# Fractal stage: the running extremes read x from DRAM a second time, in 32 pieces per sample through a four-slot ring, and the statistics of x move to other units

### What does this kernel compute?

```python
def _gn(v, G=16, eps=1e-5):
    B_, H_, W_, C_ = v.shape
    g = v.reshape(B_, H_, W_, G, C_ // G)
    m = jnp.mean(g, axis=(1, 2, 4), keepdims=True)
    s = jnp.var(g, axis=(1, 2, 4), keepdims=True)
    return ((g - m) / jnp.sqrt(s + eps)).reshape(v.shape)

def _L0_conv_ref(x, gamma, beta, moving_mean, moving_var):
    x = sample_min_max_scaling(x)              # (x - mn) / (mx - mn + 1e-7), mn and mx per sample
    measures = jnp.stack([box_sum(x, r) for r in SCALES], axis=-1)   # boxes of side 2, 4, 8, 16
    log_measures = jnp.log(measures + EPS_K)
    mean_lm = jnp.mean(log_measures, axis=-1, keepdims=True)
    num = jnp.sum((log_measures - mean_lm) * dls, axis=-1)
    den = jnp.sum(dls ** 2)
    alphas = num / den
    return (alphas - moving_mean) / jnp.sqrt(moving_var + BN_EPS) * gamma + beta

x = x + _L0_conv_ref(_gn(x), ...)
x = x + _L1_conv_ref(_gn(x), ...)
...
```

### What does the change do?

`extremes_of_x` takes the running maxima and minima from a ring `XS` of four slots. The GpSimd engine issues 32 loads per sample into it, each 112 rows x 14 columns x 32 channels (448 floats a row), from the same x in DRAM, as `maxed` counts the ring's slots free. Pieces are compared in units 0 to 4, 10 and 11 (`MAXED`), four or five a unit, and the 32 `bn_stats` (`moments_of_x`) stand in units 5 to 9 (`COUNTED`), six or seven a unit. `fold` has one level less and moves from unit 10 to unit 12. The store of each row tile is issued as soon as that tile is put back. The buffer `ab2` is held in the later passes only.

```diff
--- before.py
+++ after.py
@@ -220,10 +220,15 @@
         par4 = z.sb("par4", [P, 4, C])
         alp = z.sb("alp", [P, 2, C])
         mv = z.sb("mv", [P, 4, C])
-        run = z.sb("run", [P, 2, YQ * C])
-        MM = z.sb("MM", [P, 2, C])
-        mx = z.sb("mx", [P, 2, C])
-        nm = z.sb("nm", [P, 2])
+        R = H // 2
+        YS = 14
+        PIECES = 2 * W // YS
+        SLOTS = 4
+        XS = z.sb("XS", [R, SLOTS, YS * C])
+        run = z.sb("run", [R, 2, YS * C])
+        MM = z.sb("MM", [R, 2, C])
+        mx = z.sb("mx", [R, 2, C])
+        nm = z.sb("nm", [R, 2])
         ext = z.sb("ext", [2, 3])
         rng = z.sb("rng", [P, 4])
         credit = z.sb("credit", [1, 2])
@@ -234,14 +239,17 @@
         total = z.sb("total", [P, 2, T, G])
         spread = z.sb("spread", [P, 2, T, G])
         COUNT = 2 * W
+        MAXED = (0, 4, 9, 14, 18, 22, 22, 22, 22, 22, 22, 27, 31)
+        COUNTED = (0, 0, 0, 0, 0, 0, 6, 12, 19, 26, 32)
         PS = z.ps("PS", [P, 8, 512])
         STX, ST1 = PS[:, 7, 256:512], PS[:, 7, 0:256]
 
         names = ("const_in", "xs_ready", "h_ready", "m_ready", "ln_done", "t_ready",
                  "z_ready", "x1_ready", "x_back", "spread_done", "zps_ready", "zev_done", "modes_ready", "modes_out", "modes_stored",
                  "coef_ready", "sx_in", "sx_out", "s1_in", "s1_out", "root_in", "root_out",
-                 "dve_step", "setup")
+                 "dve_step", "setup", "maxed")
         sem = {n: z.sem(n) for n in names}
+        piece_in = [z.sem(f"piece_in{k}") for k in range(SLOTS)]
         x_in = [[z.sem(f"x_in{k}{t}") for t in range(T)] for k in range(2)]
         x1_stored = [z.sem(f"x1_stored{t}") for t in range(T)]
         block = z.enter_context(nc.Block())
@@ -280,8 +288,8 @@
                 sp.dma_start(X[:, s.par, t], d["x"][s.e, ROW0[t]:ROW0[t] + P]).then_inc(x_in[s.par][t], 16)
 
             def finish(s, following):
-                after(sp, sem["x_back"], U(s, UN))
                 for t in range(T):
+                    after(sp, sem["x_back"], U(s, UN - T + t + 1))
                     r0 = t * (H // 2)
                     sp.dma_start(d["x1"][s.e, r0:r0 + H // 2], X[ONCE[t], s.par, t])\
                       .then_inc(x1_stored[t], 16)
@@ -325,10 +333,25 @@
             pool.wait_ge(sem["root_in"], 1)
             pool.tensor_tensor(mv[:, 1], mv[:, 0], half[:], ALU.pow).then_inc(sem["root_out"], 1)
 
+            def pieces(e, first, end):
+                for k in range(first, end):
+                    t, q = divmod(k, PIECES // 2)
+                    if k < SLOTS:
+                        after(pool, sem["maxed"], e * (2 * PIECES - 2) + (2 * (k - SLOTS) + 2))
+                    else:
+                        after(pool, sem["maxed"], e * (2 * PIECES - 2) + 2 * max(k - SLOTS, 1))
+                    pool.dma_start(XS[:, k % SLOTS], d["x"][e, t * R:t * R + R, q * YS:q * YS + YS, :]
+                                   .rearrange("r y c -> r (y c)")).then_inc(piece_in[k % SLOTS], 16)
+
+            AHEAD = MAXED[5] + SLOTS + 1
+            pieces(0, 0, PIECES)
             root(sx, 2)
+            pieces(1, 0, PIECES)
             root(sx, 3)
             with pool.Fori(0, B - 2) as i:
+                pieces(i + 2, 0, AHEAD)
                 root(s1, i * 2 + 4)
+                pieces(i + 2, AHEAD, PIECES)
                 root(sx, i * 2 + 5)
             root(s1, 2 * B)
             root(s1, 2 * B + 1)
@@ -496,7 +519,7 @@
                         sx.pe_variance(pe, STX, once, lambda s: s, sem["sx_out"])
                     if nxt and u == 12:
                         after(pe, sem["sx_in"], nxt.e * 4 + 3)
-                        pe.matmul(STX[0:2, 64:64 + P], nm[:], ident[:], start=True, stop=True)\
+                        pe.matmul(STX[0:2, 64:64 + R], nm[:], ident[0:R, 0:R], start=True, stop=True)\
                           .then_inc(sem["sx_out"], 1)
                     if nxt and u == 13:
                         after(pe, sem["sx_in"], nxt.e * 4 + 4)
@@ -587,43 +610,45 @@
                                              .to_broadcast([P, T * G, 2]), scale, None, ALU.mult)
                 last.then_inc(sem["s1_in"], 1)
 
-            def stats_of_x(s, k):
-                t, cg = divmod(k, NCG)
-                if cg == 0:
+            def moments_of_x(s, i):
+                t, g = divmod(i, G)
+                if g == 0:
                     after(dve, x_in[s.par][t], s.use * 16 + 16)
-                now = X[:, s.par, t, cg * YQ:cg * YQ + YQ, :].rearrange("p y c -> p (y c)")
-                if k > 0:
+                last = dve.bn_stats(sx.bn[:, t, g, :], X[:, s.par, t, :, 2 * g:2 * g + 2])
+                if i == T * G - 1:
+                    last.then_inc(sem["sx_in"], 1)
+
+            def extremes_of_x(s, k):
+                done = s.e * (2 * PIECES - 2)
+                for p in (0, 1) if k == 1 else (k,):
+                    after(dve, piece_in[p % SLOTS], s.e * (16 * PIECES // SLOTS) + (p // SLOTS * 16 + 16))
+                for j, op in enumerate((ALU.max, ALU.min)):
                     if k > 1:
-                        steps.settle()
-                    first = X[:, s.par, 0, 0:YQ, :].rearrange("p y c -> p (y c)")
-                    for j, op in enumerate((ALU.max, ALU.min)):
-                        steps.done(dve.tensor_tensor(run[:, j], first if k == 1 else run[:, j], now, op))
-                for g in (2 * cg, 2 * cg + 1):
-                    last = dve.bn_stats(sx.bn[:, t, g, :], X[:, s.par, t, :, 2 * g:2 * g + 2])
-                if k == 2 * NCG - 1:
-                    last.then_inc(sem["sx_in"], 1)
-
-            def fold():
-
+                        after(dve, sem["maxed"], done + (2 * k - 3 + j))
+                    dve.tensor_tensor(run[:, j], XS[:, 0] if k == 1 else run[:, j], XS[:, k % SLOTS], op)\
+                       .then_inc(sem["maxed"], 1)
+
+            def fold(s):
                 ops = (ALU.max, ALU.min)
-                for n in (14, 7):
-                    steps.settle()
-                    for j in range(2):
-                        steps.done(dve.tensor_tensor(run[:, j, 0:n * C], run[:, j, 0:n * C],
-                                                     run[:, j, n * C:2 * n * C], ops[j]))
+                n = YS // 2
+                after(dve, sem["maxed"], s.e * (2 * PIECES - 2) + (2 * PIECES - 2))
+                for j in range(2):
+                    steps.done(dve.tensor_tensor(run[:, j, 0:n * C], run[:, j, 0:n * C],
+                                                 run[:, j, n * C:2 * n * C], ops[j]))
                 steps.settle()
                 for j in range(2):
-                    steps.done(dve.tensor_reduce(MM[:, j], run[:, j, 0:7 * C].rearrange("p (y c) -> p c y", c=C),
+                    steps.done(dve.tensor_reduce(MM[:, j], run[:, j, 0:n * C].rearrange("p (y c) -> p c y", c=C),
                                                  axis=AX.X, op=ops[j]))
+                steps.settle()
 
             def extremes(s):
 
-                steps.done(dve.tensor_tensor(mx[:, 0], MM[:, 0], sx.row(0), ALU.mult))
-                steps.done(dve.scalar_tensor_tensor(out=mx[:, 1], in0=MM[:, 1], scalar=-1.0, in1=sx.row(0),
+                steps.done(dve.tensor_tensor(mx[:, 0], MM[:, 0], sx.row(0)[0:R], ALU.mult))
+                steps.done(dve.scalar_tensor_tensor(out=mx[:, 1], in0=MM[:, 1], scalar=-1.0, in1=sx.row(0)[0:R],
                                                     op0=ALU.mult, op1=ALU.mult))
                 steps.settle()
-                steps.done(dve.tensor_tensor(mx[:, 0], mx[:, 0], sx.row(1), ALU.add))
-                steps.done(dve.tensor_tensor(mx[:, 1], mx[:, 1], sx.row(1), ALU.subtract))
+                steps.done(dve.tensor_tensor(mx[:, 0], mx[:, 0], sx.row(1)[0:R], ALU.add))
+                steps.done(dve.tensor_tensor(mx[:, 1], mx[:, 1], sx.row(1)[0:R], ALU.subtract))
                 steps.settle()
                 dve.tensor_reduce(nm[:], mx[:], axis=AX.X, op=ALU.max).then_inc(sem["sx_in"], 1)
 
@@ -649,7 +674,7 @@
                         sx.dve_deviations(dve, steps, STX, sem["sx_in"])
                     if nxt and u == 13:
                         after(dve, sem["sx_out"], nxt.e * 4 + 3)
-                        steps.done(dve.tensor_reduce(ext[:, 0:1], STX[0:2, 64:64 + P], axis=AX.X, op=ALU.max))
+                        steps.done(dve.tensor_reduce(ext[:, 0:1], STX[0:2, 64:64 + R], axis=AX.X, op=ALU.max))
                         steps.settle()
                         dve.tensor_scalar(ext[:, 1:3], ident[0:2, 0:2], ext[:, 0:1], None, ALU.mult)\
                            .then_inc(sem["sx_in"], 1)
@@ -660,9 +685,8 @@
                                 sums(cur, u + 1, level)
                         elif nxt:
                             sums(nxt, 0, level)
-                    if nxt and u == 10:
-                        fold()
                     if nxt and u == 12:
+                        fold(nxt)
```

(18 more changed lines are left out.)

### What does the profiler show before the change?

How to read it: one execution, slowest core, us unless ns; L and a number is a source line. 1 busy time by engine, 2 the same in 40 slices (tenths; PEclk the granted TensorE clock), 3 DMA queues, 4 the chain that set the end, 5 groups by cost and what they waited for, 6 DMA issues and landing times. The chain is left out here.

```text
span 7970.4 us, 108046 instructions
## 1 busy us (share of the span) xinstructions
PE 6708.9 (84%) x35680; PEld 4239.3 (53%) x35680; DVE 5427.4 (68%) x10777; ACT 3991.1 (50%) x5926; POOL 334.4 (4%) x274
## 2 busy tenths in 40 slices
PE   5888888887888888849999979999999999636998
PEld 2444445444444445537777755565666666523443
DVE  7888888888888888755666665555555555366665
ACT  4777787777777777832222213434343434201211
POOL 0000000000000000001000000000000000000101
PEclk9899999888888898979999989999999999668999
DMA  1111111111111111156566667767676766399999
GB/s 79 71 71 70 71 66 42 48 59 71 71 71 71 71 71 71 34 160 207 194 198 206 209 219 177 179 165 178 163 182 164 180 166 170 108 331 282 319 330 306
DMA packets 793681, 1176.73 MB, mean 148 GB/s; under 512 B 201842, under 2 KB 683618, under 8 KB 780226
## 3 DMA queue, kind: packets, MB, share of 16 engines
q1 hardware_dynamic: 640450, 916.81, 38.0%
q10 hardware_dynamic: 133120, 140.54, 6.7%
q0 software_dynamic: 19712, 114.31, 3.6%
HBM read 706.59 MB, written 464.91 MB: 147 GB/s over the span
## 5 line engine op out<-in xcount | busy, mean ns | idle before, releaser
L451 PE MATMUL a_PS<-a_H,a_band 128*128 128x448 f32 x5120 | 2196.3, 586 | 354.4 <-DVE a_H L556 227.7
L451 PEld LDWEIGHTS a_PS<-a_H,a_band 128*128 128x128 f32 x5120 | 1026.4, 206 | 1374.1 <-issue 1095.8
L1263 PE MATMUL d_PS<-d_N,d_Bd 128*128 128x504 f32 x3072 | 1376.2, 600 | 80.2 <-ACT d_R L1370 56.8
L365 ACT ACTIVATE a_L<-a_PS,a_eps 128x896 f32<-128x896 f32 x1024 | 1024.8, 1001 | 444.6 <-PE a_PS L451 443.7
L1263 PEld LDWEIGHTS d_PS<-d_N,d_Bd 128*128 128x128 f32 x3072 | 577.5, 194 | 735.4 <-issue 731.8
L1446 DVE TENSOR_TENSOR d_X<-d_R,d_X 128x504 f32<-128x504 f32 x512 | 347.9, 679 | 878.0 <-ACT d_R L1370 878.0
L374 ACT ACTIVATE a_X<-a_L,a_alp 128x224 f32<-128x224 f32 x1024 | 816.4, 798 | 5.9 <-DVE a_L L565 5.9
L563 DVE TENSOR_TENSOR a_L<-a_L 128x1792 f32<-128x1792 f32 x256 | 517.6, 2022 | 361.4 <-ACT a_L L365 361.2
L1370 ACT ACTIVATE d_R<-d_PS,d_b 128x504 f32<-128x504 f32 x512 | 347.3, 681 | 781.9 <-PE d_PS L1263 673.2
L1121 DVE SCALAR_TENSOR_TENSOR c_XO<-c_PS,c_XC 128x128 f32<-128x128 f32 x1792 | 471.2, 409 | 317.8 <-PE c_PS L993 317.8
L1574 DVE TENSOR_TENSOR e_OUT<-e_PS,e_X 112x224 f32<-112x224 f32 x1024 | 430.4, 538 | 262.4 <-PE e_PS L1528 172.8
(11 more groups left out here) (188 smaller groups left out, 7604.4 us busy)
## 6 DMA issues: line engine op xcount, KB each, us to landing
d_X<-tmp_x SPq DMA_DIRECT2D x512, 252.0 KB, 5.0
a_X<-in_x SPq DMA_DIRECT2D x32, 3584.0 KB, 18.7
c_XC<-tmp_x SPq DMA_DIRECT2D x224, 512.0 KB, 4.5
tmp_x<-d_X SPq DMA_DIRECT2D x512, 204.8 KB
tmp_x<-a_X SPq DMA_DIRECT2D x32, 3136.0 KB, 18.9
tmp_x<-c_XO SPq DMA_DIRECT2D x128, 784.0 KB, 6.8
d_XR<-tmp_x ACTq DMA_DIRECT2D x256, 392.0 KB, 5.6
e_X<-tmp_x SPq DMA_DIRECT2D x128, 784.0 KB, 15.5
```

Source lines behind the costliest of these rows:

```text
L365: act.activation(out, PS[:, b0:b0 + 2, 0:2 * W], ACT.Ln, bias=eps[:, 0:1]).then_inc(sem["ln_done"], 1)
L451: last = pe.matmul(PS[:, 2 * (j % 2) + k, 0:2 * W], band[:, pos, :], Hb[:, u % 2, level, y1:y1 + HALF, :].rearrange("p y c -> p (y c)"), s ...
L1263: last = pe.matmul(PS[:, c % 2, 0:NW], Bd[:, c * 3 + s, :], N2[:, c % 4, :, s:s + NY], start=(s == 0), stop=(s == 2))
```

### How fast was the old version?

| | before |
|---|---|
| median of 3 runs | 7976.0 us (7972.32 to 7978.59) |
| span of the profiled execution | 7970.4 us |
| PE, DVE, ACT, POOL busy over the span | 84%, 68%, 50%, 4% |
| box sums on PE (L451), 5120 matmuls | 2196.3 us busy, 586 ns each |
| logarithms on ACT (L365), 1024 | 1024.8 us busy, 1001 ns each |
| subtraction of logarithms on DVE (L563), 256 | 517.6 us busy, 2022 ns each; idle before it 361.4 us, waiting for ACT |
| running extremes on DVE (L600), 448 of them | 466.5 us busy, 1083 ns each |
| software DMA queue (POOL's) | 19712 packets, 114.31 MB |

### What was expected?

VectorE was to bound units 0 to 12 and a 10.8 us floor the other three; 7976 - 270 (placing its work) + 60 (ring) gave 7765 us, between 7700 and 7880 us.

### What happened to the run time?

Slower: a run takes 0.92% more time than it did.

The changed kernel takes 8049.3 us (median of 4 runs, 8041.2 to 8052.1) against 7977.3 us: 1.0092 times as long, 95% interval 1.0078 to 1.0106. It is slower by 72 us; 7765 us was forecast.

A forecast was written before the change was run, and what follows sets the result against it.

The forecast's parts named there:

- The limit: Fractal stage: VectorE sets the pace in units with statistics (19.33 of 19.50 us busy); units without take 10.8 us.
- the 270 us of gain: Fractal stage: 18 us a sample saved by placing VectorE's work in other units, times 15 samples.
- The comparisons: VectorE, units with pieces: 618 ns each, about 0.54 us overlapped; 62 make 33 us a sample against about 31 us before.
- the wait for x: First unit with statistics: VectorE's 12.47 us wait for the load of x goes, its first reader now standing in unit 5.
- the term for the ring: Loads of pieces, sharing DMA engines with x's store and load in units 2 to 4: 4 us a sample, 60 us in all.
- strongest way to the other side: Every piece waits for its landing, 1 us more for each of 31: 31 us lost against 18 gained, about 8170 us.
- slower: The whole changed kernel takes longer than the kernel before: chance 0.09, against 0.88 for faster.
- The sum by units: Fractal stage: the larger of VectorE's 11 to 14 us (units 0 to 12) and the 10.8 us floor, about 197 us a sample.

### Why was the prediction wrong?

**The main cause.** The changed kernel takes 8049.3 us against 7977.3 us, 72 us more, because VectorE waits for the pieces of x that it compares: they come through a ring of four slots, and the waits add up to 304.5 us over the fractal stage, 29 us of it in the first sample and about 18 us in each of the 15 others. With only the first four pieces of a sample loaded and the same comparisons done, the kernel took 7778.5 us: the refills cost 271 us. The pieces are asked for while the bulk, which is the store of x1 and the load of the next x, fills the DMA engines (share 0.97 to 1.00), and there they land after 11.8 us in the median of the sample shown instead of 3.

**The limit was named rightly.** The prediction said that VectorE sets the pace where statistics stand and that the rest is bound to 10.8 us a unit, 197 us a sample instead of 215, which gave the 270 us of gain. It did not write that sum out unit by unit, so the period is its test. Without the ring's refills the period was 196.4 to 200.2 us, and 194.3 to 194.7 us in the fastest version, with the bulk cut up, fewer pieces beside it and one matmul moved. The comparisons cost what was said (618 ns), and the wait for x went.

**The step that failed is the term for the ring: "I take 4 us a sample, 60 us in all".** It should have been 271 us. The prediction saw that the pieces would share the DMA engines with the bulk (share 1.04 and 0.73), then priced the sharing by a landing of 2.8 us, taken where those engines were less loaded: their share was 0.62 in the 1000 us in which those loads ran. It also looked in the wrong place. It took the clash from the kernel before, in units 2 to 4, but the change stores earlier, and the clash moved to units 0 to 2: over 14 samples VectorE waited 9.3, 7.4 and 2.2 us a sample there and nothing in units 3 and 4. In its strongest way to the other side it did price a wait of a microsecond for each piece, 8170 us, but gave "slower" a chance of 0.09 only. What happened lies between: not each of 31 pieces waits, five or six a sample do, in the one shown for 10.9, 2.7, 4.9, 0.6 and 0.6 us.

**A term that was left out: what stands behind the last statistics.** Spreading puts pieces into units 10 and 11 and the fold into unit 12, just ahead of the extremes that TensorE waits for with the next unit's work behind it. TensorE's wait grew from 1.1 to 6 us a sample. With that one matmul put behind the unit's other matmuls the changed kernel took 7990.1 us, 59 us less. The sum by units treated the three engines as if only the busiest mattered, and had no term for a hand-over in the middle of a unit.

**A second one: the first sample.** 15 samples were counted, and the first, where nothing overlaps, was taken as even. Its statistics need 32 pieces while two samples are being loaded; the first logarithms are subtracted 28 us later than before (125.94 against 97.62 us). Without the refills 17 us of that remain.

If they add, the terms close: 7976 - 270 (as forecast) + 271 (refills) + 59 (matmul) + 17 (first sample, rest) is 8053 us, against 8049.3 measured.

**Right for a reason that was hardly valued.** Of the gain that was forecast, half needs neither the ring nor the spreading. In the kernel before, the store of each row tile issued as soon as that tile is back, alone, gave 7840.8 us (0.9832 of its time), because that store leaves 11 us earlier and the load of the next x 13 us earlier; the 15 waits for x had been 135.7 us in all, and 134 us were gained. The change had this gain in it and spent it: with the store late again, the changed kernel took 8205.1 us.

**What could be had.** With the bulk transfers cut into 8 by columns, the matmul moved, and 3 to 4 pieces instead of 4 to 5 in units 0 to 4, the kernel took 7715.4 us, 3.3% under the kernel before and below the 7765 us forecast. So the idea behind the sum was sound, and most of the loss was in how the pieces were fetched.

**What stays open.** Why cutting the bulk's rows of 28672 bytes into 8 helps the pieces and cutting them into 2 does not. Over 14 samples each they landed after 10.2 us in the median beside whole rows, 10.4 us beside halves and 6.8 us beside eighths. With halves VectorE waited 25 us more for the ring over the stage (329.7 against 304.5 us) and the kernel took 8082.6 us, 33 us more; no run tells what held the pieces back there. A deeper ring was not tried.

### What carries over to other kernels?

Price a small transfer by its landing time in the stretch in which it will run: take the DMA share of those units first, and if it is near 1, do not use a landing from elsewhere. Look for that stretch in the schedule of the changed kernel, since the change may move it. Ask less of a shallow ring there, and cut the rows of the bulk transfer beside it; here one without the other gave 83 and 103 us, both together 281 us, and cutting the rows in half only gave nothing. When work is moved later in a loop, look at what is handed to another engine behind it, and take apart a change of several parts: here a two-line part gained 134 us alone, and the rest spent it.

### What was not expected of the hardware?

- A load of 196 KB in rows of 1792 bytes, which lands in 3.0 us in the median, took 11.8 us (up to 18.6 us) beside transfers of whole rows of 28672 bytes, and 6.0 us beside the same bytes in rows of 3584, in one sample each (10.2 and 6.8 us over 14 samples); the DMA engines' share was 0.92 in both. Beside rows of 14336 bytes it took 10.4 us, no less than beside whole rows.
- Each row of 28672 bytes was one packet: 7 more cuts a row and 448 more transfers raised the packets from 640450 to 701378, to the unit.
- With transfers of 16 whole rows each, the DMA engines moved 195 GB/s beside the pieces (1881 to 1970 us), where with transfers of 112 and 128 rows they moved 319 GB/s (1849 to 1900 us), at a share of 0.93 and 0.92. The kernel took 8483.8 us with them.
